# A sparse graph-attention layer: results kept in x's place and stored behind the adjacency, smaller units, portioned last tile

**Trace summary.** How to read it: one execution, slowest core, us unless ns; L and a number is a source line. 1 busy time by engine, 2 the same in 40 slices (tenths; PEclk the granted TensorE clock), 3 DMA queues, 4 the chain that set the end, 5 groups by cost and what they waited for, 6 DMA issues and landing times.

```text
span 913.4 us, 10244 instructions
## 1 busy us (share of the span) xinstructions
PE 669.5 (73%) x2613; PEld 396.4 (43%) x2654; DVE 512.2 (56%) x2272; ACT 595.3 (65%) x498; POOL 557.4 (61%) x570
## 2 busy tenths in 40 slices
PE   1887886576877686768777678578787688777674
PEld 1665563143543453435434444345354345334363
DVE  8888666433465147434653356355746266766652
ACT  2666667765768687677676687667676586666311
POOL 3222211677647772777377754777777777777772
PEclk9999998786987888888979889779899788889777
DMA  8999999999999999999999999999999999999331
GB/s 306 381 386 399 399 373 405 406 399 385 387 398 401 401 402 406 402 400 403 408 397 400 402 379 416 402 399 353 408 400 401 402 357 402 401 402 371 101 76 48
DMA packets 77579, 337.12 MB, mean 369 GB/s; under 512 B 16438, under 2 KB 30842, under 8 KB 44752
## 3 DMA queue, kind: packets, MB, share of 16 engines
q1 hardware_dynamic: 39296, 270.68, 74.3%
q0 software_dynamic: 29008, 57.39, 17.8%
q10 hardware_dynamic: 9216, 8.39, 2.7%
HBM read 344.85 MB, written 16.81 MB: 396 GB/s over the span
## 4 chain that ended last, share of the span: by engine, by line
PE 26%; POOL 20%; DVE 20%; issue 17%; DMA 12%; ACT 2%; POOLq 1%; SPq 0%; ACTq 0%; DVEq 0%
POOL gathered L474 20%; PE ps L643 13%; PE ps L603 9%; DVE winners L781 6%; DMA gathered<-table,index 6%; DMA x_sb<-x 4%; PE ps L581 3%; DMA adj_sb<-adj 3%; DVE remaining L791 2%; ACT signs L491 2%; DVE stats L692 1%; DVE shortlists L788 1%; DVE slots L788 1%; DVE gathered L720 1%; DVE exp_out L880 1%
## 5 line engine op out<-in xcount | busy, mean ns | idle before, releaser
L474 POOL DMA_INDIRECT gathered<-table,index x512 | 516.9, 1010 | 222.2 <-issue 165.8
L491 ACT ACTIVATE signs<-adj_sb,below 128x2048 bf16<-128x2048 int32 x256 | 505.5, 1998 | 94.6 <-DMA adj_sb<-adj 94.2
L603 PE MATMUL ps<-signs,scaled 128*128 128x512 bf16 (+2 forms) x996 | 282.7, 428 | 81.0 <-ACT signs L491 78.9
L643 PE MATMUL ps<-gathered,weights 128*128 128x258 f32 x1024 | 269.7, 423 | 14.2 <-DVE weights L863 14.2
L643 PEld LDWEIGHTS ps<-gathered,weights 128*128 128x128 f32 x1024 | 218.5, 216 | 72.0 <-DVE weights L863 19.4
L603 PEld LDWEIGHTS ps<-signs,scaled 128*128 128x128 bf16 (+2 forms) x1024 | 101.8, 109 | 229.1 <-ACT signs L491 108.6
L781 DVE MAX8 winners<-ps 128x8 f32<-128x128 f32 x512 | 104.4, 279 | 91.5 <-PE ps L603 91.2
L592 PE MATMUL ps<-column,column_lhs 128*128 128x512 bf16 x115 | 46.5, 488 | 93.2 <-DVE winners L781 86.5
L844 DVE TENSOR_TENSOR logits<-s_spread,gathered 128x64 f32<-128x64 f32 x64 | 14.4, 225 | 177.9 <-DMA gathered<-table,index 177.7
L524 ACT ACTIVATE relu_out<-ps,recip 128x256 f32<-128x256 f32 x64 | 30.1, 470 | 96.8 <-DVE recip L873 96.6
L462 POOL DMA_DIRECT2D table<-gathered x32 | 22.8, 714 | 96.7 <-DVE s_cols L724 96.7
(11 more groups left out here) (97 smaller groups left out, 393.2 us busy)
## 6 DMA issues: line engine op xcount, KB each, us to landing
adj_sb<-adj SPq DMA_DIRECT2D x256, 1024.0 KB, 13.3
table<-gathered POOLq DMA_DIRECT2D x32, 257.0 KB, 11.8
gathered<-table,index POOLq DMA_INDIRECT x512, 6.1
out<-result ACTq DMA_DIRECT2D x64, 128.0 KB, 7.7
x_sb<-x POOLq DMA_DIRECT2D x13, 512.0 KB, 14.3
x_sb<-x SPq DMA_DIRECT2D x3, 512.0 KB, 7.7
w_ext<-L_gnn_W SPq DMA_DIRECT2D x1, 256.0 KB, 3.8
bound<-L_gnn_a SPq DMA_DIRECT2D x2, 128.0 KB, 6.3
```

What stands on the lines that cost most here:

```text
L474: pool.indirect_dma_start(out=gathered[:, t % RING, q, 0:ROW], out_offset=None, in_=table, in_offset=bass.IndirectOffsetOnAxis(ap=index[:, ...
L491: nc.scalar.activation(signs[:, n % SIGN_RING, :, :], adj_sb[:, n % ADJ_RING, :, :], ACT.Sign, bias=below[:, :]).then_inc(signs_done, 1)
L603: last = nc.tensor.matmul(sums[h][rows, cols], scaled[:, at, 0:u.groups], signs[:, n % SIGN_RING, h, cols], start=False, stop=(at == u.n - 1))
L643: last = nc.tensor.matmul(out_ps[q], weights[:, q, i, :], gathered[:, t % RING, i, :], start=(i == 0), stop=(i == PAIRS - 1))
```

**Starting point.**

| | us |
|---|---|
| median of 3 runs (lowest to highest) | 911.91 (910.59 to 914.14) |
| the profiled execution's own time | 915.23 |
| its span in the profile | 913.4 |
| busy: TensorE / ScalarE / GpSimd / VectorE | 669.5 / 595.3 / 557.4 / 512.2 |
| moved by DMA | 337.12 MB, 369 GB/s over the span |

**Computes.**

```python
h = jnp.maximum(_layernorm(x, axis=-1), 0.0)
h = h @ W1 + b1
e = leaky_relu((h @ a1)[:, None] + (h @ a2)[None, :] + b2, 0.2)
attention = jnp.where(adj > 0, e, -1e12)
attention = softmax(attention, axis=1)
out = x + elu(attention @ h)
```

**Modification.** Results are written over `x_sb`, and are stored by SyncE in ten DMAs that stand in its queue behind all loads of the adjacency; the 64 stores of ScalarE's queue, and the waits on them, go. The units are one of 8 tiles, eleven of 4, five of 2 and two of 1, where they were five of 8, four of 4 and four of 2. For units of fewer than 8 tiles the sums of a step lie in one bank and are taken after each step, not after each pair of steps, and the slots of a unit are turned about a step earlier. `tile_steps` has other constants. In the last step ScalarE takes all four signs before it normalises. The last tile is worked through in three portions, of 4, 2 and 2 gathers, and the checks for all but that tile stand ahead of it.

```diff
 SHORT = 32
+SHORT_ALONE = 24
 PAIRS = 8
...
-UNIT_TILES = (8,) * 5 + (4,) * 4 + (2,) * 4
+UNIT_TILES = (8,) + (4,) * 11 + (2,) * 5 + (1,) * 2
 CHUNKS = 4
...
 HEAD = BATCHES // CHUNKS
-GATHER_STEPS = 0.8
+GATHER_STEPS = 0.85
+INDEX_LAG = 2.3
+ROWS_LAG = -0.6
+SUMS_LAG = 2.05
+PORTIONS = ((0, 4), (4, 6), (6, 8))
+STORES = tuple((t, t + OCTET) for t in range(0, 56, OCTET)) + ((56, 60), (60, 62), (62, 63), (63, 64))
 JB = 8
...
-    steps, free = [], 0.0
+    steps, summed, free = [], [], 0.0
     for u in units:
-        ready = u.final + 2.6
-        for _ in range(u.n):
-            free = max(free, ready) + GATHER_STEPS
-            steps.append(int(free + 0.2))
-            if u.final == STEPS - 1:
-                steps[-1] = max(STEPS, steps[-1])
-    for t in range(2, len(steps)):
-        steps[t] = max(steps[t], steps[t - 2] + 1)
+        for t in range(u.tile0, u.tile0 + u.n):
+            free = max(free, u.final + INDEX_LAG, summed[t - RING] if t >= RING else 0.0) + GATHER_STEPS
+            step = math.ceil(free + ROWS_LAG)
+            if t >= 2:
+                step = max(step, steps[t - 2] + 1)
+            if u.final == STEPS - 1 or step >= STEPS:
+                step = max(step, STEPS, steps[t - 1] + 1)
+            steps.append(step)
+            summed.append(step + SUMS_LAG)
     return steps
...
+    def shortlists_of(u):
+        return max(1, u.n // 2)
...
+    def short(u):
+        return SHORT if u.n > 1 else SHORT_ALONE
...
+    def portions(t):
...
+        if t < last_tile:
+            return [(t + 1, 0, PAIRS)]
+        return [(t + 1 + n, lo, hi) for n, (lo, hi) in enumerate(PORTIONS)]
...
+            for lo, hi in STORES:
+                sp.wait_ge(result_ready, hi)
+                sp.dma_start(out_rows[:, lo:hi, :], x_sb[:, lo:hi, :]).then_inc(out_stored, 16)
+            sp.wait_ge(out_stored, 16 * len(STORES))
...
                         pool.wait_ge(pv_done, t - RING + 1)
-                    for q in range(PAIRS):
-                        pool.indirect_dma_start(
-                            out=gathered[:, t % RING, q, 0:ROW], out_offset=None, in_=table,
-                            in_offset=bass.IndirectOffsetOnAxis(ap=index[:, t * PAIRS + q:t * PAIRS + q + 1], axis=0),
-                            bounds_check=N - 1, oob_is_err=False).then_inc(rows_in[t % RING], 16)
+                    for n, lo, hi in portions(t):
+                        landed = rows_in[t % RING] if t < last_tile else last_rows_in[n - TILES]
+                        for q in range(lo, hi):
+                            pool.indirect_dma_start(
+                                out=gathered[:, t % RING, q, 0:ROW], out_offset=None, in_=table,
+                                in_offset=bass.IndirectOffsetOnAxis(ap=index[:, t * PAIRS + q:t * PAIRS + q + 1], axis=0),
+                                bounds_check=N - 1, oob_is_err=False).then_inc(landed, 16)
...
-            def store(t):
-                act.wait_ge(result_ready, t + 1)
-                act.dma_start(out_tile[t], result[:, t % 2, :]).then_inc(out_stored[t % 2], 16)
...
+            for k in range(STEPS):
                 for c in range(CHUNKS):
-                    if k < STEPS:
-                        take_signs(k * CHUNKS + c)
+                    take_signs(k * CHUNKS + c)
                     if k < HEAD:
...
                     if c == 0:
-                        for t in tiles(k - 1):
-                            exponents(t)
-                    if c == 1:
-                        for t in tiles(k - 2):
-                            normalise(t)
-                    if c == 2:
-                        for t in tiles(k - 3):
-                            store(t)
-            for q in range(2):
-                act.wait_ge(out_stored[q], 16 * (TILES // 2))
+                        exponents_of(k - 1)
+                    if c == (2 if k < STEPS - 1 else 3):
+                        normalise_of(k - 2)
+            for k in range(STEPS, last_step + 1):
+                exponents_of(k - 1)
+                normalise_of(k - 2)
+            for n, lo, hi in portions(last_tile):
+                exponents(last_tile, n, lo, hi)
+                if lo == 0:
+                    normalise(last_tile - 1)
+            normalise(last_tile)
             act.wait_ge(flag_ready, 1)
...
                 at, _, part = u.chunk(k - u.first, c)
-                rows = slice(part * u.groups, (part + 1) * u.groups)
                 pe.wait_ge(signs_done, n + 1)
                 for h in range(2):
+                    to, ends = sums[k % 2], at == u.n - 1
+                    if u.n == OCTET:
+                        to, rows, lhs = sums[h], slice(0, P), scaled[:, at, :]
+                    elif u.n > 1:
+                        rows, lhs = slice((part + h) * u.groups, (part + h + 1) * u.groups), scaled[:, at, 0:u.groups]
+                    else:
...
+                        rows, lhs = slice(part * u.groups, (part + 2) * u.groups), scaled[:, h, 0:2 * u.groups]
+                        ends = h == 1
                     for s in range(PIECE // SUB):
                         cols = slice(s * SUB, (s + 1) * SUB)
-                        last = nc.tensor.matmul(sums[h][rows, cols], scaled[:, at, 0:u.groups],
-                                                signs[:, n % SIGN_RING, h, cols], start=False, stop=(at == u.n - 1))
+                        last = nc.tensor.matmul(to[rows, cols], lhs, signs[:, n % SIGN_RING, h, cols],
+                                                start=False, stop=ends)
                 last.then_inc(packs_done, 1)
...
                 q = t % 2
-                pe.wait_ge(weights_ready, GROUP_COLS * (t + 1))
                 if t >= 2:
                     pe.wait_ge(acts_done, t - 1)
-                for i in range(PAIRS):
-                    last = nc.tensor.matmul(out_ps[q], weights[:, q, i, :], gathered[:, t % RING, i, :],
-                                            start=(i == 0), stop=(i == PAIRS - 1))
+                for n, lo, hi in portions(t):
+                    pe.wait_ge(weights_ready, GROUP_COLS * n)
+                    for i in range(lo, hi):
+                        last = nc.tensor.matmul(out_ps[q], weights[:, q, i, :], gathered[:, t % RING, i, :],
+                                                start=(i == 0), stop=(i == PAIRS - 1))
                 last.then_inc(pv_done, 1)
...
             pe.wait_ge(column_ready, 1)
-            for k in range(last_step + 1):
-                if k < STEPS and k % 2 == 0:
+            for k in range(STEPS):
+                u = unit_of_step[k]
+                if u.n < OCTET:
+                    number_columns(k, u)
+                elif k % 2 == 0:
                     for h in range(2):
-                        number_columns(k + h, unit_of_step[k])
+                        number_columns(k + h, u)
                 for c in range(CHUNKS):
-                    if k < STEPS:
-                        add_signs(k, c, unit_of_step[k])
+                    add_signs(k, c, u)
                     if k < HEAD:
...
                         spread_s1(0)
-                    if c == 0 and k - 2 in number and number[k - 2] < len(units) - 1:
-                        turn_slots(number[k - 2])
                     if c == 0 and k - 1 in number and units[number[k - 1]].split > 1:
...
                             weigh(t)
-                if k == STEPS:
-                    turn_slots(len(units) - 1)
+                if k - 1 in number:
+                    turn_slots(number[k - 1])
                 for t in tiles(k + 1):
...
                         spread_s1(t // OCTET)
+            merge(len(units) - 1)
+            turn_slots(len(units) - 1)
+            for k in range(STEPS - 1, last_step + 1):
+                for t in tiles(k):
+                    weigh(t)
             pe.wait_ge(flag_ready, 1)
...
                 by_seg = sums[k % 2].rearrange("p (c s) -> p s c", s=SEGS)
-                dve.wait_ge(packs_done, (k | 1) * CHUNKS + CHUNKS)
+                dve.wait_ge(packs_done, ((k | 1) if u.n == OCTET else k) * CHUNKS + CHUNKS)
                 for s in range(SEGS):
...
                 j = (k - u.first) // 2
+                taken = winners[:, 2 * j:min(2 * j + 2, u.n), :].rearrange("p o c -> p (o c)")
                 dve.wait_ge(keys_taken, k + 1)
-                pick(shortlists[:, j, :], winners[:, 2 * j:2 * j + 2, :].rearrange("p o c -> p (o c)"), remaining[:, :],
-                     order).then_inc(shortlisted, 1)
+                pick(shortlists[:, j, 0:short(u)], taken, remaining[:, 0:taken.shape[1]], order).then_inc(shortlisted, 1)
...
                 dve.wait_ge(s1_order, 2 * v + 2)
-                dve.wait_ge(rows_in[t % RING], 16 * PAIRS * (t // RING + 1))
+                if t < last_tile:
+                    dve.wait_ge(rows_in[t % RING], 16 * PAIRS * (t // RING + 1))
+                else:
```

(158 more changed lines are left out.)

49 lines of the change are left out of this document (23 added, 26 removed).

**Effect.** Run time went down by 1.0%.

| | before | after |
|---|---|---|
| median of 5 runs, us (lowest to highest) | 912.93 (910.59 to 916.31) | 905.26 (901.73 to 906.86) |
| span of the profiled execution, us | 913.4 | 904.4 |

The ratio is 0.990, 95% interval 0.987 to 0.992: faster by 1.0%, where 4% were forecast. Two marks divide each span into three stretches: the end of the last signs and the end of the last gather.

A forecast was written before the change was run, and what follows sets the result against it. The adjacency stream was taken to bound the kernel until the last signs, then the index and GpSimd's gathers. Terms 21 + 9 + 4 + 1 - 2 = 33 us, plus 3 us allowance: 912 - 36 = 876 us, range 862 to 892.

The forecast's parts named there:

- A last unit of one tile, and slots turned earlier, save 9 us of the tail: In the tail, 8 gathers instead of 16 stay behind the last index, saving 10.4 us, of which 8 to 10 expected.
- Until the last signs the adjacency stream is the limit: From the start to the last signs, adjacency DMAs bound the kernel: ScalarE waits 94.2 us, DMA share 1.01 at 395 GB/s.
- moving the stores brings 21 us: In the adjacency stream, taking the stores out makes the last signs end 21 us earlier.
- The 8.39 MB are worth 21 us: In the adjacency stream, 8.39 MB of stores taken out at 395 GB/s give 21 us.
- sums that no longer wait at pair ends 3 us more: At the ends of step pairs, sums no longer wait: an allowance of 3 us.
- Six more units only cost VectorE time, which hides: In mid stream, six additional units cost VectorE some 7 us each, hidden since it is busy 106 of 200 us.
- Stores in the tail cost 1 to 3 us: In the tail, the moved stores run mostly beside gathers that GpSimd paces, at a price of 1 to 3 us.
- Portions bring 4 us at the end: In the last tile, only a quarter of the 6.15 us of matmuls stays behind the last gather, saving 4 us.
- earlier checks 1 us: At the end of the kernel, checks put forward save another 1 us.
- Slower by a static order that stalls, 918 us: In each step, VectorE's smaller lists hold up sums or gathers, the stream stalls, about 918 us; chance of slower 0.04.

**Why the prediction was wrong in size, and where.**

The direction held and the size did not: 905.3 us, not 876. The main cause of the measured outcome is in two parts. The stream of the adjacency became 17.4 us shorter, since the change lifted two limits together: the stores beside the adjacency, and the late lumps in which GpSimd got its indices. Then 10.8 us of that were lost again between the last signs and the last gather, nearly all in one wait of 10.25 us for a buffer that the new order of the last step frees late. Forecast were 24 us won in the stream, 7 behind it and 5 at the end. The profiled span misses the forecast by 27 us: 6.6 in the stream, 17.8 between the last signs and the last gather, 2.6 at the end.

1. *A last unit of one tile, and slots turned earlier, save 9 us of the tail.* This is the step that failed most: from the last signs to the last gather it took 10.8 us more, not less. The term counted the gathers behind the last index (16, then 8), but the index did not set the end. Before, GpSimd went from gather to gather without waiting for it. The gathers that still stood behind the last signs did, 31 of them before and 30 after, at 1.3 us each 39 to 40 us in both kernels. So there was nothing to save here without fewer gathers left over. And the term left out what frees the gathers' buffers. In the last step VectorE made the lists of the last unit before the weights of tiles 58 and 59. Tile 62's gather needs tile 58's buffer, and waited 10.25 us for it. With those weights put ahead of the lists, and tile 58 weighed between merging and turning, the kernel took 893.5 us (0.978 of the kernel before, where the change had 0.990), that wait was 1.86 us, and the last gather ended at 878.4 and not 889.4 (8.4 us of that from the shorter wait).

2. *"Until the last signs the adjacency stream is the limit", and moving the stores brings 21 us.* The reasoning of this step failed, though its number came near. ScalarE's 94.2 us of waiting for adjacency DMAs and a DMA share of 1.01 were read as the only limit. The same profile had 177.7 us in which VectorE waited for gathered rows, with GpSimd going from gather to gather at 1.3 us each from tile 32 to tile 63 (256 gathers in 337 us, and then the end). With the stores alone moved the kernel took 913.5 us, against 914.9 for the one before, and the last signs ended at 855.7, no earlier. With all but the stores changed it took 918.9 against 915.8. With both, 905.3 against 912.9. Each part lifts one limit and runs into the other. That the last signs came 17.4 us earlier, near the 21, is in part luck, since the stores alone did not bring it.

3. *The 8.39 MB are worth 21 us, and sums that no longer wait at pair ends 3 us more.* Only stores that had run beside the adjacency can be moved out of it: in the kernel before, 56 of the 64 tiles had their results by the last signs, which is 7.3 MB or, as an estimate, 18.6 us at 395 GB/s. Put back into the changed kernel, the stores made the last signs end at 853.2 and not 837.9, 15.3 us later. For the 3 us there was no row, and nothing of the size shows.

4. *Six more units only cost VectorE time, which hides.* The cost did hide: VectorE's busy time rose from 512.2 to 548.4 us, and the stream came out shorter. But the small units were the needed half and not overhead. With units of 8 for tiles 8 to 39 put back in the changed kernel, which left the tail's units small, it took 917.5 us against 915.8: an index for eight tiles comes in one piece, GpSimd waited 15.5 to 16.7 us for each, and tile 32 began at 559.7 us, as before, where the change had it at 508.8. The last 256 gathers then needed 344 us.

5. *Stores in the tail cost 1 to 3 us.* Without the seven big ones, so that tiles 0 to 55 were not written, the kernel took 907.5 us, no less than with them. This cost was not seen; 1 or 2 us would not show.

6. *Portions bring 4 us at the end, and earlier checks 1 us.* The end became 2.4 us shorter, and by the trace the portions had no part in it: from the last gather to the last result it took 12.2 us before and 12.1 after. VectorE stood before the first portion's logits until tile 62 was weighed (889.28), then did 1.6 us of checks, and TensorE did all 16 matmuls of the last tile in one piece of 6.50 us. The gain lies behind the result, where the checks had ended last. No run moved the checks alone. With the first portion ahead of that wait and the checks behind the third one, in the kernel with its last step mended, the matmuls did come in three pieces. The time, 894.8 us against 893.5, showed no gain: the last portion waited for its rows, and the checks then stood in the way of the last tile's inversion for 1.3 us.

7. *Slower by a static order that stalls, 918 us.* This rival named the right kind of mechanism and the wrong place: the order cost 8 to 10 us in one step at the end, and nothing that shows in the stream.

The kernel with its last step mended still stands 17.5 us above the forecast. Of its span (892.2 us, where the forecast comes to 877.4) 4.7 us are the stream, 8.8 the stretch from the last signs to the last gather, which was 42.5 us long with 30 gathers in it, and 1.4 the end. The other 2.7 us lie in the base, since the forecast started from 912 us and the profiled span before was 913.4. So more than half of the gap is again in the stretch whose left-over gathers were not counted. What holds the stream there is open.

**What to carry to other kernels.**

When an engine waits for one resource in a static program, list every other long wait of the same stretch before pricing its relief: a wait of 178 us on another engine may be the next limit, and relieving one of two may bring nothing. Price a tail by the work that the slowest engine in it has left when it begins, and not by the last input of that engine unless the trace shows it waiting for that input. For a ring of buffers, count what frees a buffer as well as what fills it, and put the work that frees it ahead of long work on the same engine. Producers that deliver in lumps starve a consumer that has no slack later, so smaller lumps can be worth more than the overhead they add.

**What the runs showed of the hardware.**

TensorE overlaps matmuls with narrow outputs when they go to different halves of the output's partitions; that they are narrow is not enough. Before, eight sign matmuls of a 128x128 array took 1.89 us at a granted clock of 1.00 (2.4 GHz). Eight that were 64 columns wide, and all went to the same half, in two banks, took as long at the same clock:

```profile
414.79 1.89 PE L603 MATMUL ps<-signs,scaled 128*128 128x512 bf16 x8
...
563.23 1.91 PE L603 MATMUL ps<-signs,scaled 128*64 128x512 bf16 x8
```

After, eight that are 64 columns wide, and which go in pairs to the one half and the other, in one bank, took 1.06 us at the same clock:

```profile
408.21 1.06 PE L654 MATMUL ps<-signs,scaled 128*64 128x512 bf16 x8
```

That is 1.8 times as fast, and over the kernel the sign matmuls' busy time fell from 282.7 to 176.6 us. The Trainium skill's page "TensorEngine Tiling (Array Packing)", section "Theoretical Speedup", gives up to 2 times for a dimension of at most 64; the trace agrees, with 1.8.

Beside this the mean granted clock was lower: in the window from 500 to 700 us 0.78 and not 0.87, with TensorE busy for 141.99 us and not 148.91. With units of 8 put back for tiles 8 to 39 the clock from 155 to 560 us was 0.85, as in the kernel before (0.85) and not as in the changed one (0.79), so it goes with the small units; that the lower busy time is the reason is not shown. A matmul of the weighted sums took 496 ns in the mean and not 423. What that costs in the stream was not measured. In the tail the 16 matmuls of a tile took 3.7 us at a granted clock of 1.00 and 6.5 us at 0.57, a mean between the levels of 1.2 and 2.4 GHz.

GpSimd's indirect DMAs are paced by their issue: where GpSimd waits for nothing else, a gather is 1.00 us busy and 0.30 us follow before the next, in every kernel here. The changed kernel shows it at a DMA share of 1.02 (446 to 830 us) as at 0.34 (867 to 890 us). The Trainium skill's page "DMA: Bandwidth & Descriptors", section "SWDGE vs HWDGE vs iDMA", says that descriptors of DMAs issued from GpSimd are computed by software on it. The trace agrees with a price per DMA that traffic doesn't change; it can't show the software.
